# Scattered rows of a mixture-of-experts layer: GpSimd waits for each pair in batches 0 to 5

## The chip, the cores and the metric

One core of a Trainium2 chip runs the whole program. The metric is the device time of one execution in microseconds. The kernel before took 604.07 us as the median of three runs (603.26 to 605.38).

## What is computed

The reference is one transformer layer on 8 sequences of 256 tokens with 256 features: grouped-query attention with a distance bias and a layer norm, then a feed-forward layer of experts with a second layer norm.

```python
x = L0_attn_x
x = _layernorm(x + _L0_attn_ref(x, Wq, Wk, Wv, Wo), axis=-1)
...
w, idx = _gate(xf, gate_w)
c = jnp.zeros((T, E), xf.dtype).at[jnp.arange(T)[:, None], idx].add(w)
g = jnp.einsum('td,eid->tei', xf, w11)
u = jnp.einsum('td,eid->tei', xf, w33)
act = jax.nn.silu(g) * u
y = jnp.einsum('tei,te,edi->td', act, c, w22)
shared = jax.nn.silu(xf @ sw1.T) * (xf @ sw3.T) @ sw2.T
```

## The kernel before

The kernel has three stages. In the **attention stage** a loop over 8 batches of 256 tokens (two tiles of 128) runs on TensorE, ScalarE and VectorE. The queries and keys of a batch are split into a high and a low part, stored by SP to scratch memory (`store_qk`, L349 to L360) and read back in a packed layout (`pack`, L362 to L376), two batches ahead of their use. Beside a batch's attention VectorE does the layer norm of the batch before (`ln_apply`, which writes the rows at L1035) and the routing of the batch two back (`router`), which ends in the table `position` at L1118: for each token and each of its 6 experts, the row of the HBM array `routed` to which this token goes.

GpSimd then **scatters** the batch. `dispatch` (from L1318) waits for the batch two back on its own semaphore, fills in the row codes (L1321), waits for `position`, and issues 12 indirect DMAs (L1327): two tiles times 6 experts, each with 128 rows of 275 floats, 140.8 KB in all, one row per partition to an address of its own. All 12 of a batch raise `scattered[par]`, one semaphore for the even batches and one for the odd, by 16 each when they land. There are four row buffers, so `ln_apply` waits, before it writes a buffer, for the scatters of the batch four back. Nothing else in the attention stage waits for a scatter.

In the **middle**, TensorE computes the shared feed-forward layer (L631, L640) while SP and ScalarE load 12 MB of expert weights (`load_weights`, L335). SP then waits at L436, in order, for the pads, for all scatters of both semaphores, and at L437 for the slot table, and only then loads the sorted rows.

In the **expert stage** 128 slots of 128 sorted rows each run through the expert of the slot: SP loads `xg` from `routed` (L443), TensorE turns the rows (L682) and multiplies (L690, L706), GpSimd scatters the results (L1337). A last stage adds a token's six results and normalises.

The order of the work is written out by hand in each engine's program, with semaphores between them; GpSimd has no other work than `dispatch` for the 8 batches in turn and then the result scatters.

Of the kernel before, what the change touches and what calls it, by code (L numbers as in the profile page):

```python
# [29 lines left out]
BATCH, SEQ, DIM = 8, 256, 256  # L30
# [8 lines left out]
RGROUPS, TOPG, TOPK = 8, 4, 6  # L39
# [33 lines left out]
def need_apart(eng, semaphore, value, passed):  # L73


    need(eng, semaphore, value)
    if not isinstance(value, int):
        eng.sem_inc(passed, 1)
# [32 lines left out]
def build(nc, xT, x, wq, wk, wv, wo, bias, consts, gate_w, expert_weights, sw1, sw3, sw2, out):  # L111
    ctx, early = ExitStack(), ExitStack()
    with ctx:
# [3 lines left out]
        def sem(name):  # L117
            return ctx.enter_context(nc.semaphore(name))
# [158 lines left out]
        scattered = [sem(f"scattered{i}") for i in range(2)]  # L277
# [1029 lines left out]
        @block.gpsimd  # L1307
        def _(pool):
            pool.memset(empty[:, 0:DIM], 0.0).then_inc(pool_set_up, 1)
            pool.memset(empty[:, DIM:DIM + 1], float(NO_ROW)).then_inc(pool_set_up, 1)  # L1310
            pool.memset(empty[:, DIM + 1:ROW], 0.0).then_inc(pool_set_up, 1)
            pool.iota(codes[:], [[P * TOPK, TILES], [1, TOPK]], base=0, channel_multiplier=TOPK
                      ).then_inc(pool_set_up, 1)

            for i in range(ROW_BUFS):
                pool.memset(rows[i][:, :, AT_BASE:AT_BASE + 1], 0.0).then_inc(pool_set_up, 1)

            def dispatch(b, par, h):  # L1318

                need_apart(pool, scattered[par], 16 * 2 * TOPK * h, passed)  # L1320
                pool.tensor_copy(rows[b % ROW_BUFS][:, :, AT_CODE:AT_CODE + TOPK], codes[:, bass.ds(2 * b, 2), :]  # L1321
                                 ).then_inc(codes_copied, 1)
                need_apart(pool, gate_step, GATE_STEPS * b + GATE_STEPS, passed)
                need_apart(pool, codes_copied, b + 1, passed)
                for t in range(2):
                    for j in range(TOPK):
                        pool.indirect_dma_start(  # L1327
                            routed, bass.IndirectOffsetOnAxis(ap=position[b % ROW_BUFS][:, t, j:j + 1], axis=0),
                            rows[b % ROW_BUFS][:, t, :], None).then_inc(scattered[par], 16)

            pool.wait_ge(pool_set_up, 4 + ROW_BUFS)
            for b in range(BATCH):
                dispatch(b, b % 2, b // 2)

            def send(k, count):
                need_apart(pool, ey_ready[k], count, passed)
                pool.indirect_dma_start(  # L1337
                    expert_out, bass.IndirectOffsetOnAxis(ap=out_row[:, k:k + 1], axis=0),
                    ey[k], None, bounds_check=TOKENS * TOPK - 1, oob_is_err=False
                ).then_inc(ey_sent[k], 16)  # L1340

            with pool.Fori(0, SLOTS // UNROLL) as i:
                count = pool.snap(i + 1)
                for k in range(UNROLL):
                    send(k, count)
# [58 lines left out]
```

## Time and profile before

| | |
|---|---|
| median of 3 runs | 604.07 us |
| the profiled execution's own time | 605.21 us |
| its span, first to last instruction | 603.0 us |
| TensorE busy | 490.3 us (81%) |
| VectorE, ScalarE busy | 354.8 us (59%), 332.0 us (55%) |
| GpSimd busy | 221.9 us (37%) |
| the 96 scatters of L1327 on GpSimd | 93.4 us, 973 ns each |
| mean granted clock of TensorE | 0.921 |
| chain that ended last | PE 57%, DVE 16%, ACT 10%, DMA 8%, POOL 1% |

The profiled execution took 605.21 us, 1.14 us more than the median; 2.2 us of it lie outside the span. In the profile PE is TensorE, DVE is VectorE, ACT is ScalarE, POOL is GpSimd and SP is SyncE, and a q behind the name is the engine's queue. A busy time of GpSimd on an indirect DMA is the time in which it makes the transfer's descriptors, and not the time of the transfer, which is seen only in the packets of queue q0. All times are microseconds from the start of the span unless marked ns.

### The profile page before, as it was taken

The page shows a single profiled execution, that of the slowest core. Times are in us where ns is not written, and L with a number is a line of the kernel's source. Part 1 is how long each engine was busy: PE and PEld are TensorE (multiplying, and loading weights), DVE is VectorE, ACT ScalarE, POOL GpSimd, SP SyncE. Part 2 cuts the span into 40 slices and gives each one's busy share as a digit, 9 for nine tenths or more (in the row PEclk, how much of TensorE's full clock was granted, in tenths as well). Part 3 has the DMA queues.
Part 4 walks back from the last instruction along what each step waited for, and adds up shares of the span by engine and source line. Part 5 has one row for each costly group of instructions (what it writes and reads, how often), then busy time and mean ns, then how long its engine had stood idle before and what let it go on. Part 6 is the DMA issues. An engine that isn't in the chain of part 4 may idle for free.

```text
span 603.0 us, 11939 instructions
## 1 busy us (share of the span) xinstructions
PE 490.3 (81%) x2806; PEld 373.3 (62%) x2807; DVE 354.8 (59%) x1744; ACT 332.0 (55%) x1093; POOL 221.9 (37%) x244
## 2 busy tenths in 40 slices
PE   4276887877786876697989999999999999994873
PEld 3264665656665755444557777777777777772662
DVE  3045477787959788745535555555555555552596
ACT  1079687887868878321115555555555555553123
POOL 0000000435270716473604555555555555554000
PEclk9779888989889779887999999999999999998797
DMA  4777789779677613499633444444444445421992
GB/s 134 171 208 221 156 201 269 197 220 232 156 199 169 188 50 127 159 414 415 236 94 116 133 138 134 131 144 137 135 132 138 145 142 144 128 67 59 420 414 83
DMA packets 67991, 107.87 MB, mean 179 GB/s; under 512 B 9189, under 2 KB 55018, under 8 KB 66416
## 3 DMA queue, kind: packets, MB, share of 16 engines
q1 hardware_dynamic: 54016, 75.15, 44.3%
q0 software_dynamic: 10752, 26.13, 12.7%
q10 hardware_dynamic: 3184, 6.13, 2.8%
q8 instruction: 18, 0.29, 0.2%
q14 instruction: 21, 0.17, 0.1%
HBM read 64.03 MB, written 43.33 MB: 178 GB/s over the span
## 4 chain that ended last, share of the span: by engine, by line
PE 57%; DVE 16%; ACT 10%; DMA 8%; issue 6%; SPq 2%; POOL 1%; ACTq 0%; DVEq 0%; POOLq 0%
PE bank L690 19%; PE bank L706 10%; ACT probs L789 6%; PE bank L631 5%; PE bank L682 5%; PE bank L534 3%; DVE s_neg L967 3%; ACT pT L800 3%; PE bank L471 3%; PE bank L640 2%; DMA k_scratch<-k_lo 2%; DMA k_pack<-k_scratch 2%; PE bank L698 2%; DMA xt<-xT 1%; PE bank L517 1%
## 5 line engine op out<-in xcount | busy, mean ns | idle before, releaser
L1337 POOL DMA_INDIRECT expert_out<-ey_all,out_row x128 | 125.8, 983 | 124.2 <-ACT ey_all L892 70.7
L1327 POOL DMA_INDIRECT routed<-rows,position x96 | 93.4, 973 | 206.2 <-DVE position L1118 178.6
L690 PE MATMUL bank<-expert_w,xgT 128*128 x512 | 134.9, 386 | 10.6 <-issue 9.7
L789 ACT ACTIVATE probs<-s_neg,m_neg 128x128 f32<-128x128 f32 (+1 forms) x256 | 114.1, 454 | 44.0 <-DVE m_neg L967 43.8
L690 PEld LDWEIGHTS bank<-expert_w,xgT 128*128 128x128 f32 x512 | 87.1, 190 | 34.8 <-issue 21.1
L967 DVE CUSTOM_DVE_ANT_0 s_neg<-bank,bias_sb 128x128 f32<-128x128 f32 (+1 forms) x256 | 78.2, 352 | 50.1 <-PE bank L503 49.1
L1243 DVE SCALAR_TENSOR_TENSOR pick_of<-xg,slot_e 128x12 f32<-128x12 f32 x128 | 29.8, 233 | 107.4 <-ACT eg L886 103.1
L892 ACT ACTIVATE ey_all<-bank,pick 128x256 f32<-128x256 f32 x128 | 60.7, 474 | 56.2 <-PE bank L706 56.2
L706 PE MATMUL bank<-expert_w,eaT 128*128 x256 | 80.3, 395 | 2.7 <-DVE eaT L1264 1.8
L503 PE MATMUL bank<-k_pack,q_pack 128*128 128x256 f32 (+1 forms) x128 | 58.2, 463 | 12.3 <-DMA k_pack<-k_scratch 11.2
L886 ACT ACTIVATE eg<-bank 128x128 f32<-128x128 f32 x128 | 35.5, 278 | 49.4 <-PE bank L690 47.4
L517 PE MATMUL bank<-cst,probs 128*128 128x128 f32 x256 | 44.5, 302 | 20.8 <-ACT probs L789 20.2
L800 ACT ACTIVATE pT<-bank 128x512 f32<-128x512 f32 x96 | 56.5, 589 | 0.7 <-PE bank L517 0.7
L876 ACT ACTIVATE xgT<-bank 128x256 f32<-128x256 f32 x128 | 48.1, 376 | 9.3 <-PE bank L682 9.3
L517 PEld LDWEIGHTS bank<-cst,probs 128*128 128x128 f32 x256 | 31.7, 153 | 31.5 <-ACT probs L789 30.6
L789 ACT ACTIVATION_READ_ACCUMULATOR probs<-s_neg,m_neg 128x1 f32 x256 | 50.8, 198 | 0.0
L682 PE MATMUL bank<-cst,xg 128*128 128x128 f32 x256 | 48.7, 273 | 0.6 <-issue 0.6
L682 PEld LDWEIGHTS bank<-cst,xg 128*128 128x128 f32 x256 | 35.9, 141 | 13.6 <-issue 0.9
L706 PEld LDWEIGHTS bank<-expert_w,eaT 128*128 128x128 f32 x256 | 38.3, 189 | 9.1 <-issue 7.5
L520 PE MATMUL bank<-cst,probs 128*128 128x128 f32 x128 | 21.9, 297 | 19.5 <-ACT pT L800 19.4
L747 PE MATMUL bank<-expert_w,cst 128*128 128x256 f32 x96 | 26.8, 437 | 13.5 <-DMA expert_w<-expert_out 13.3
L1264 DVE COPY eaT<-bank 128x128 f32<-128x128 f32 x128 | 36.3, 284 | 1.2 <-PE bank L698 1.2
(155 smaller groups left out, 716.8 us busy)
## 6 DMA issues: line engine op xcount, KB each, us to landing
xg<-routed SPq DMA_DIRECT2D x128, 137.5 KB, 2.1
expert_w<-expert_out SPq DMA_DIRECT2D x16, 768.0 KB, 14.5
expert_w<-expert_weights SPq DMA_DIRECT2D x9, 1024.0 KB, 15.6
q_pack<-q_scratch SPq DMA_DIRECT2D x32, 256.0 KB
routed<-empty SPq DMA_DIRECT2D x8, 550.0 KB, 12.8
k_pack<-k_scratch SPq DMA_DIRECT2D x16, 256.0 KB
expert_w<-expert_weights ACTq DMA_DIRECT2D x3, 1024.0 KB, 17.3
xt<-xT SPq DMA_DIRECT2D x9, 256.0 KB, 8.7
```

The costliest lines, as they stand in the source:

```text
L503: pe.matmul(SCORES[u][:, 0:2 * n], q_pack[par][:, 2 * g + pair, P * qb:P * qb + P], k_pack[par][:, g, :, 0:n], start=True, stop=True).then ...
L517: last = pe.transpose(pb[:, at:at + P], probs[g % 2][qb][:, r, 0:P], ident)
L682: last = pe.transpose((KV_BANK, Q_BANK)[at % 2][:, P * c:P * c + P], xg[at][:, P * c:P * c + P], ident)
L690: last = pe.matmul(S_BANK[k % 2][:, 0:2 * INTER], xgT[k % 4][:, c, :], w13_sb[c][:, bass.ds(e, 1), :].rearrange("p a n -> p (a n)"), start ...
L706: pe.matmul(DOWN[at % 2][:, 0:DIM], eaT[at % 2][:], w2_sb[:, bass.ds(e, 1), :].rearrange("p a n -> p (a n)"), start=True, stop=True).then_ ...
L789: act.activation(probs[g % 2][qb][:, 2 * pair + r, :], s_neg[u][:, r, 0:n], ACT.Exp, bias=m_neg[:, u, r:r + 1], scale=-1.0, accum_out=row_ ...
L800: act.activation(dst.rearrange("p r t -> p (r t)"), T_BANK[(3 * g + j) % 2][:], ACT.Copy).then_inc(pt_copied, 1)
L876: act.activation(xgT[at % 4][:].rearrange("p c t -> p (c t)"), (KV_BANK, Q_BANK)[at % 2][:, 0:DIM], ACT.Copy).then_inc(xg_copied[at], 1)
L892: act.activation(ey[at], DOWN[at % 2][:, 0:DIM], ACT.Copy, scale=pick[:, at, 0:1]).then_inc(ey_ready[at], 1)
L967: dve.tensor_tensor_reduce(out=s_neg[u][:, r, 0:n], in0=SCORES[u][:, n * r:n * r + n], in1=bias_sb[:, REP * g + 2 * pair + r, SEQ - n:SEQ] ...
L1327: pool.indirect_dma_start(routed, bass.IndirectOffsetOnAxis(ap=position[b % ROW_BUFS][:, t, j:j + 1], axis=0), rows[b % ROW_BUFS][:, t, :] ...
L1337: pool.indirect_dma_start(expert_out, bass.IndirectOffsetOnAxis(ap=out_row[:, k:k + 1], axis=0), ey[k], None, bounds_check=TOKENS * TOPK - ...
```

## The change

GpSimd gets a wait after every second scatter of a batch, for batches 0 to 5. `dispatch` has a new argument `paced`, which is true for those batches. After the second, fourth and sixth scatter of the first tile, and after the second and fourth of the second tile, GpSimd waits until every scatter issued so far has landed: five waits a batch, 30 in all. After the last two of a batch there is no wait, and batches 6 and 7 keep their 12 in a row. No instruction is added to another engine, none is removed or moved, and the data are the same.

```diff
-            def dispatch(b, par, h):
+            def dispatch(b, par, h, paced):
...
                         pool.indirect_dma_start(
                             routed, bass.IndirectOffsetOnAxis(ap=position[b % ROW_BUFS][:, t, j:j + 1], axis=0),
                             rows[b % ROW_BUFS][:, t, :], None).then_inc(scattered[par], 16)
+                        if paced and j % 2 == 1 and (t == 0 or j < TOPK - 1):
+                            pool.wait_ge(scattered[par], 16 * (TOPK * (2 * h + t) + j + 1))
...
             for b in range(BATCH):
-                dispatch(b, b % 2, b // 2)
+                dispatch(b, b % 2, b // 2, b < BATCH - 2)
```

On GpSimd, at the first batch, the program's order is the following before; `scattered0` is the semaphore of the even batches.

```order
L1321 CAST rows<-codes 128x2x6 [waits pool_set_up]
L1327 DMA routed<-rows,position 69760x275 [waits codes_copied,gate_step]
L1327 DMA routed<-rows,position 69760x275 x11
L1321 CAST rows<-codes 128x2x6
L1327 DMA routed<-rows,position 69760x275 [waits codes_copied,gate_step]
```

Now the eleven scatters behind the first of the batch stand apart, every other one with a wait ahead of it:

```order
-L1327 DMA routed<-rows,position 69760x275 x11
+L1327 DMA routed<-rows,position 69760x275
+L1327 DMA routed<-rows,position 69760x275 [waits scattered0]
+L1327 DMA routed<-rows,position 69760x275
+L1327 DMA routed<-rows,position 69760x275 [waits scattered0]
+L1327 DMA routed<-rows,position 69760x275
+L1327 DMA routed<-rows,position 69760x275 [waits scattered0]
+L1327 DMA routed<-rows,position 69760x275
+L1327 DMA routed<-rows,position 69760x275 [waits scattered0]
+L1327 DMA routed<-rows,position 69760x275
+L1327 DMA routed<-rows,position 69760x275 [waits scattered0]
+L1327 DMA routed<-rows,position 69760x275
```

Nothing changed place; the third, fifth, seventh, ninth and eleventh scatter of the batch, and so the first cast and scatter of the next batch behind them, now stand behind a landing.

## Rows read from the trace of the kernel before

**Rows 1.** Timeline of GpSimd (start us, us, line, [idle before, releaser]).

```profile
112.25 1.14 POOL L1327 DMA_INDIRECT routed<-rows,position  x1 [110.44 <-DVE position L1118]
113.69 0.97 POOL L1327 DMA_INDIRECT routed<-rows,position  x1 [0.31 <-issue]
...
127.40 0.21 POOL L1321 CAST rows<-codes 128x12 f32<-128x12 int32 x1
139.71 0.99 POOL L1327 DMA_INDIRECT routed<-rows,position  x1 [12.10 <-DVE position L1118]
...
224.13 0.98 POOL L1327 DMA_INDIRECT routed<-rows,position  x1 [12.54 <-DVE position L1118]
...
246.66 1.07 POOL L1327 DMA_INDIRECT routed<-rows,position  x1 [7.32 <-DVE position L1118]
...
262.73 0.98 POOL L1327 DMA_INDIRECT routed<-rows,position  x1 [0.78 <-POOL rows L1321]
...
287.94 0.98 POOL L1327 DMA_INDIRECT routed<-rows,position  x1 [10.02 <-DVE position L1118]
...
301.97 0.97 POOL L1327 DMA_INDIRECT routed<-rows,position  x1 [0.30 <-issue]
```

**Rows 2.** Waits of SP's queue (us in total, times, longest us).

```profile
SPq L436 <- DMA routed<-rows,position: 34.0, 1, 34.0
```

**Rows 3.** Line L436, SP's wait for the scatters: when it let go.

```profile
L436 SPq EVENT_SEMAPHORE  x1: 17/17/17, 304.6 to 304.6; - x1
```

**Rows 4.** Timeline of SP: the first loads of sorted rows.

```profile
305.78 22.53 SPq L443 DMA_DIRECT2D xg<-routed  x14
```

**Rows 5.** Tile xg: its loads, from issue to landing.

```profile
DMA to landing us min/median/max: 2.0/2.1/3.6
```

**Rows 6.** Timeline of TensorE: the first turn of sorted rows.

```profile
313.42 0.63 PE L682 MATMUL bank<-cst,xg 128*128 128x128 f32 x4 [0.56 <-issue]
```

**Rows 7.** Line L1035, VectorE writes a row buffer: first and last.

```profile
L1035 DVE TENSOR_SCALAR rows<-resid,mv,small x16: 395/410/605, 79.7 to 261.8; 128x256 f32<-128x256 f32 x16
```

**Rows 8.** Timeline of VectorE: the last step of batch 4's routing.

```profile
223.68 0.17 DVE L1118 SCALAR_TENSOR_TENSOR position<-top_idx,rank 128x12 int32<-128x12 uint32 x1
```

**Rows 9.** The only DMA queue with packets from 139.71 to 145.9 us.

```profile
q1 hardware_dynamic: 1383, 1.33, 114.1%
```

**Rows 10.** GpSimd's DMA queue in the whole run (packets, MB, share of 16 engines).

```profile
q0 software_dynamic: 10752, 26.13, 12.7%
```

**Rows 11.** The same queue while batches 0, 1, 2, 4 and 5 are issued.

```profile
q0 software_dynamic: 459, 1.37, 28.4%
...
q0 software_dynamic: 433, 1.29, 26.3%
...
q0 software_dynamic: 458, 1.35, 26.3%
...
q0 software_dynamic: 528, 1.55, 29.6%
...
q0 software_dynamic: 371, 1.12, 19.2%
```

**Rows 12.** Line L335, loads of expert weights (ns min/median/max, first and last start us).

```profile
L335 SPq DMA_DIRECT2D expert_w<-expert_weights x9: 352/504/832, 250.4 to 270.1; - x9
L335 ACTq DMA_DIRECT2D expert_w<-expert_weights x3: 335/490/832, 271.1 to 272.3; - x3
...
DMA to landing us min/median/max: 5.9/16.5/22.4
```

**Rows 13.** Timeline of TensorE behind its wait for the last stage's rows.

```profile
560.52 5.49 PE L747 MATMUL bank<-expert_w,cst 128*128 128x256 f32 x12 [9.94 <-DMA expert_w<-expert_out]
...
566.31 2.75 PE L747 MATMUL bank<-expert_w,cst 128*128 128x256 f32 x12
```

**Rows 14.** That stretch by engine (PE, PEld, DVE, ACT, POOL busy; granted clock, DMA share).

```profile
560.50:565.80 5.30, 5.28 (x13) 4.21 (x13) 0.76 (x2) 0.00 (x0) 0.00 (x0) 0.50 1.02 423
```

**Rows 15.** Chain that ended last, 100 to 250 us, shares by line.

```profile
by line: ACT probs L789 20.5%; PE bank L534 9.3%; DVE s_neg L967 9.0%; ACT pT L800 9.0%; issue 6.2%; PE bank L471 4.5%; PE bank L517 4.1%; DVE chosen L1102 3.3%; PE bank L520 3.1%; PE bank L503 3.0%; PE bank L484 2.7%; PE bank L540 2.3%; AC
```

## Prediction

> **What bounds the kernel now.** I began with the chain that ended last: GpSimd carries 1% of it, so the change touches an engine with time to spare. The first question is how much. GpSimd's timeline gives it: a batch's 12 scatters take 127.40 - 112.25 = 15.15 us, batches become ready about 27.5 us apart (112.25, 139.71), and in between GpSimd idles 12.10 us, until VectorE has written `position` [rows 1]. The end is tighter: batch 5 starts at 246.66, batch 6 follows with only the 0.78 us behind its cast, batch 7 waits until 287.94, and the last scatter is issued at 301.97 [rows 1].
>
> The second question is who waits for a scatter. SP does, for 34.0 us [rows 2], until 304.6 [rows 3]; only then does it load sorted rows, at 305.78 [rows 4], and each load needs 2.1 us [rows 5]. So the first could be used at 304.6 + 1.18 + 2.1 = 307.9. TensorE comes from the shared layer and starts on them at 313.42 [rows 6]. The last landing can thus be **5.5 us late for nothing**; after that the expert stage moves with it, and with it the end. VectorE waits for scatters too, but four batches back, and writes its last row buffer at 261.8 [rows 7]; batch 3 has landed long before in the sum below.
>
> **The change, part by part.** Nothing is removed, and no DMA is issued twice or past another queue. Thirty waits are added on GpSimd. Queued behind each are the later scatters of the batch, then the cast and the scatters of the next batch, and in the end SP.
>
> *Two scatters:* 0.97 + 0.30 + 0.97 = 2.24 us from the start of one to the end of the next [rows 1]. *Start again after a wait:* `position` ends at 223.85 [rows 8], the scatter it releases starts at 224.13 [rows 1]: 0.28 us. *Batch to batch:* 0.78 idle and 0.20 for the cast, 0.98.
>
> *Landing, from the end of the second scatter.* This wait is not in the trace, so I bound it. From below by a quiet stretch: the last scatter ends at 302.94 and SP is let go at 304.6, **1.7 us**. From above by the worst stretch: from 139.71 to 145.9 the other queue's packets alone fill the engines [rows 9], though five scatters are issued there, the first of which ends at 140.70; if it then needs the quiet 1.7 it lands at 147.6, **6.9 us** after its end. A wait below zero is excluded, as a landing can't come ahead of its issue.
>
> For the value between, I count what is in flight. A scatter makes 48 packets (10752 [rows 10] over the 96 scatters of L1327 and the 128 of L1337), a batch 576. When the last scatter of batch 4 ends, 528 have moved [rows 11]: 48, one scatter, is still out, which at 1.27 us an issue is 1.27 us, against the 1.7 us measured to landing; so I add 0.4. Batches 3 and 7 give the same (528 and 529). Batch 0 has 117 packets out, 2.4 scatters, 3.1 us, **3.5** with the 0.4; batch 1 has 143, **4.2**; batch 2 has 118, **3.5**; batch 5, with the expert weights beside it, has 205, 4.3 scatters, 5.4 us, **5.8**. I take these: they are averages over the same traffic, while the two bounds are its extremes. They include each queue's own backlog, which two in flight would lessen; against that, a count of packets misses the slowest of the 16 engines, for which a wait does wait.
>
> A paced batch then costs 6 x 2.24 + 5 x (landing + 0.28) + 0.98 = 15.8 us + 5 landings. The floor of 1.7 gives 24.3, which still fits in 27.5. With the values above:
>
> - Batch 0: 33.3, from 112.25 to 145.6. Batch 1 was ready at 139.71 and starts late: 36.8, to 182.4. Batch 2: 33.3, to 215.7.
> - Batch 3, quiet: 24.3, to 240.0.
> - Batch 4, ready at 224.13: three quiet pairs of 2.24 + 1.7 + 0.28 = 4.22, to 252.7. The weights are issued from 250.4 on, the last at 272.3, and need a median of 16.5 to land [rows 12], so they fill the engines until about 289. Two pairs of 2.24 + 5.8 + 0.28 = 8.32, to 269.3; the last pair and the step to the next batch, 3.22: 272.5.
> - Batch 5, ready at 246.66: two pairs under the weights, to 289.2; three quiet ones, to 301.8; 3.22: 305.0.
> - Batches 6 and 7, not paced: 15.15 + 0.98, to 321.1; 15.15, to 336.3. Landed at 338.0, where it was 304.6.
>
> **The sum.** First rows are usable at 338.0 + 3.3 = 341.3 instead of 313.42: 27.9 us. TensorE now stands idle ahead of the expert stage. Where it did so before, for 9.94 us, the next 12 products took 5.49 us, the same 12 later 2.75 [rows 13], at a granted clock of 0.50 [rows 14], the lower level, 1.2 GHz: I add 2.7. Together 30.6 us on the profiled execution's 605.2: 635.8. That execution lay 1.1 above the median, so **635** against 604.07.
>
> **Rivals.**
>
> *Late only under the weights.* If two in flight see nearly the quiet 1.7 in batches 0 to 4, each takes 24.3 and keeps up: batch 4 ends at 248.4, and only batch 5 is long. One pair at 4.22, four at 8.32, 3.22: 289.1; batches 6 and 7 to 320.4, landed 322.1; rows usable at 325.4, 12.0 late, with 2.7 for the clock 14.7: **619**. For it speaks that batches 3 and 4 are quiet; against it that the engines are full for the first 6 us of batch 1 with one scatter in flight or five [rows 9].
>
> *Hidden altogether.* If a landing takes 1.7 under the weights too, batch 5 ends at 272.7, batch 7 starts at 288.8 instead of 287.94, and the 0.9 us vanish in the 5.5: **604**, no change that a measurement of this kernel can tell (about 0.3%). The turning point is a mean landing under the weights of some 3 us. The trace speaks against it: 205 packets are out at batch 5's end, where a quiet batch has 48 [rows 11]. The Trainium skill ("DMA: Bandwidth & Descriptors", section "Queues, rings and completion order") says that a DMA engine takes turns between the queues it has work for, a packet at a time. By that rule a scatter would pass other traffic after a packet of it, and this rival would be the forecast; that no scatter packet moved for 6.2 us while five scatters were issued [rows 9] disagrees with it.
>
> *Faster.* Fewer scatters in flight leave the engines to the queries' and keys' round trip. Place: the attention stage, batches 0 to 2. Price: q0 held 28.4% of the engines over 15.15 us [rows 11], 4.3 us a batch, 12.9 in three: 592 with the median's 1.1 off, if the late scatters cost nothing. It decides only if a product waits for a packed transfer there; the chain from 100 to 250 us names ACT, PE and DVE lines and no DMA among its leading shares [rows 15].
>
> *Still slower.* With 6.9 in batches 0 and 1 (50.3 each, to 212.9), batch 2 falls into quiet time (to 237.2), batch 3 ends at 269.7 with two waits under the weights, batch 4 at 306.4 with three, batch 5 at 330.7, and the last landing is at 363.7: 53.6 + 2.7 more, **660**.
>
> **How the numbers follow.** Forecast, GpSimd behind from batch 0 on, roughly 622 to 650: 0.62. Late only under the weights, 612 to 622: 0.18. Still slower, above 650: 0.12. Hidden: 0.06. Faster: 0.02. The range of 8 in 10 goes from 612, the lower edge of the weights case (each tenth of a microsecond a landing moves it by 0.4), to 658, just short of the worst. Slower is 0.62 + 0.18 + 0.12 = 0.92, within 0.3% 0.06, faster 0.02.
>
> **What would show it.** Right: GpSimd's scatters of batches 0 to 5 in pairs, with idle times ended by the landing of `routed`, some 1.7 us in batch 3 and 5 to 6 under the weights; waits for `position` gone from batch 1 on; L436 let go near 338; TensorE idle for over 20 us ahead of L682, and its first slots at the lower clock. Each step fails by itself: if batch 4 starts at 224.1 the landings of batches 0 to 2 were taken too long; if batch 5 needs under 30 us, those under the weights. The forecast as a whole is wrong if L436 lets go before 310, or if the attention stage gets shorter.

## The result and the profile after

The changed kernel takes **644.36 us** (median of 10 runs, 640.68 to 646.97) against 604.51 us of the kernel before, a ratio of 1.065 with a 95% interval of 1.062 to 1.069. The profiled execution took 647.29 us, 2.9 above the median, with a span of 645.1 us: 42.1 us more than the span before, where the medians differ by 39.9.

The waits of GpSimd (line waited for: us in total, times, longest us) now look like this. All 30 new waits are there, 3.9 us each on average, and the waits for `position` are gone but for the first batch: GpSimd has no other wait for VectorE in the attention stage. A wait stands on the semaphore of the batch's own parity, so at the first pair of a batch the last two scatters of the batch before may still be out: up to four are in flight there, and two at the other pairs.

```profile
POOL routed L1327 <- DMA routed<-rows,position: 117.8, 30, 7.8
POOL routed L1327 <- DVE position L1118: 108.5, 1, 108.5
```

The timeline of GpSimd shows batch 0 pair by pair, then the first scatter of batch 1 and of batches 3 to 6, with one wait of batch 3 and two of batch 4, and the last scatter; it answers to [rows 1].

```profile
110.31 1.14 POOL L1327 DMA_INDIRECT routed<-rows,position  x1 [108.50 <-DVE position L1118]
...
115.28 0.97 POOL L1327 DMA_INDIRECT routed<-rows,position  x1 [2.56 <-DMA routed<-rows,position]
...
124.63 0.97 POOL L1327 DMA_INDIRECT routed<-rows,position  x1 [7.12 <-DMA routed<-rows,position]
...
133.40 0.97 POOL L1327 DMA_INDIRECT routed<-rows,position  x1 [6.53 <-DMA routed<-rows,position]
...
140.82 0.97 POOL L1327 DMA_INDIRECT routed<-rows,position  x1 [5.18 <-DMA routed<-rows,position]
...
149.79 0.97 POOL L1327 DMA_INDIRECT routed<-rows,position  x1 [6.73 <-DMA routed<-rows,position]
...
153.03 0.98 POOL L1327 DMA_INDIRECT routed<-rows,position  x1 [0.78 <-DVE g_eq L1068]
...
223.76 0.98 POOL L1327 DMA_INDIRECT routed<-rows,position  x1 [0.78 <-POOL rows L1321]
...
232.72 0.97 POOL L1327 DMA_INDIRECT routed<-rows,position  x1 [1.75 <-DMA routed<-rows,position]
...
248.92 0.98 POOL L1327 DMA_INDIRECT routed<-rows,position  x1 [0.78 <-DVE e_one L1053]
...
257.45 0.97 POOL L1327 DMA_INDIRECT routed<-rows,position  x1 [6.29 <-DMA routed<-rows,position]
...
281.86 0.97 POOL L1327 DMA_INDIRECT routed<-rows,position  x1 [7.75 <-DMA routed<-rows,position]
...
291.59 0.98 POOL L1327 DMA_INDIRECT routed<-rows,position  x1 [0.78 <-POOL rows L1321]
...
314.99 0.98 POOL L1327 DMA_INDIRECT routed<-rows,position  x1 [0.78 <-POOL rows L1321]
...
344.97 0.96 POOL L1327 DMA_INDIRECT routed<-rows,position  x1 [0.30 <-issue]
```

The reader should see two things. Every batch from the second on starts 0.78 us behind its cast, so the engine has no idle time left between batches. Against the kernel before it is 13.3 us late at batch 1, 27.4 at batch 3 and 44.9 at batch 5; only the quiet batch 3 gives back 2.6 us. And the price of one and the same wait goes from 1.75 us in the quiet batch 3 to 7 us in batch 0 and 7.75 in batch 4.

SP's line L436 (ns, then when it let go) answers to [rows 3], the first load of sorted rows to [rows 4], and TensorE's first turn of rows and first product to [rows 6].

```profile
L436 SPq EVENT_SEMAPHORE  x1: 17/17/17, 347.6 to 347.6; - x1
```

```profile
348.77 22.89 SPq L443 DMA_DIRECT2D xg<-routed  x15
```

```profile
351.00 0.66 PE L682 MATMUL bank<-cst,xg 128*128 128x128 f32 x2 [40.34 <-DMA xg<-routed]
...
353.25 2.07 PE L690 MATMUL bank<-expert_w,xgT 128*128 x4 [0.53 <-issue]
```

SP's wait for the scatters ends 43.0 us later than before, at 347.6 instead of 304.6. TensorE, which had been ready, stands idle for 40.34 us, and the first turn of rows starts at 351.00 instead of 313.42, **37.6 us** later; the other 5.4 us are the time that the loaded rows had waited for TensorE before. From the first turn to the last product of L690 it is 236.5 us (587.5, the last start, less 351.00), where it was 232.8 (546.2 less 313.42): 3.7 more. The remaining 0.8 lies behind that product. 37.6 + 3.7 + 0.8 = 42.1.

The first 5 us of the expert stage run at the lower clock. The table by stretch (PE, PEld, DVE, ACT, POOL busy; granted clock, DMA share, GB/s) shows 0.50, which is 1.2 GHz, after the idle time.

```profile
351.00:356.00 5.00, 4.09 (x12) 2.74 (x13) 0.25 (x2) 1.26 (x4) 0.00 (x0) 0.50 0.52 137
```

The chain that ended last has taken in what was off it before: GpSimd had 1% of it and has 6%, and the landing of `routed` is a part of its own.

```profile
PE 45%; DMA 19%; DVE 11%; issue 7%; SPq 6%; POOL 6%; ACT 5%; ACTq 0%; DVEq 0%; POOLq 0%
PE bank L690 19%; PE bank L706 10%; DMA routed<-rows,position 7%; POOL routed L1327 6%; DMA k_scratch<-k_lo 5%; PE bank L682 4%; DMA k_pack<-k_scratch 3%; ACT probs L789 3%; PE bank L534 3%; PE bank L698 2%; SPq L406 2%; DVE s_neg L967 2%; PE bank L471 2%; DMA xt<-xT 2%; ACT pT L800 1%
```

The attention stage itself neither lost nor won. From the first scatter to the first load of weights it is 248.7 - 110.31 = 138.4 us; before it was 250.4 - 112.25 = 138.2. The loads of weights by SP, as in [rows 12]:

```profile
L335 SPq DMA_DIRECT2D expert_w<-expert_weights x9: 353/457/822, 248.7 to 268.5; - x9
```

### The profile page after: what moved, and what is told of

The parts are those of the page before. It is cut to its first block, busy times and chain, and to the rows that moved or that the text cites. A ratio compares the mean times of both kernels' runs of the same rounds, so it can differ in the third digit from the quotient of the medians.

```text
span 645.1 us, 11939 instructions
## 1 busy us (share of the span) xinstructions
PE 489.6 (76%) x2806; PEld 371.4 (58%) x2807; DVE 355.7 (55%) x1744; ACT 332.2 (52%) x1093; POOL 221.6 (34%) x244
## 4 chain that ended last, share of the span: by engine, by line
PE 45%; DMA 19%; DVE 11%; issue 7%; SPq 6%; POOL 6%; ACT 5%; ACTq 0%; DVEq 0%; POOLq 0%
PE bank L690 19%; PE bank L706 10%; DMA routed<-rows,position 7%; POOL routed L1327 6%; DMA k_scratch<-k_lo 5%; PE bank L682 4%; DMA k_pack<-k_scratch 3%; ACT probs L789 3%; PE bank L534 3%; PE bank L698 2%; SPq L406 2%; DVE s_neg L967 2%; PE bank L471 2%; DMA xt<-xT 2%; ACT pT L800 1%
## 5 line engine op out<-in xcount | busy, mean ns | idle before, releaser
L1327 POOL DMA_INDIRECT routed<-rows,position x96 | 93.2, 970 | 249.5 <-DMA routed<-rows,position 117.8
L690 PE MATMUL bank<-expert_w,xgT 128*128 x512 | 137.2, 391 | 10.5 <-issue 10.2
L690 PEld LDWEIGHTS bank<-expert_w,xgT 128*128 128x128 f32 x512 | 88.7, 193 | 35.4 <-issue 21.4
L706 PE MATMUL bank<-expert_w,eaT 128*128 x256 | 80.7, 397 | 2.7 <-DVE eaT L1264 1.8
L682 PE MATMUL bank<-cst,xg 128*128 128x128 f32 x256 | 50.0, 277 | 40.7 <-DMA xg<-routed 40.7
L517 PE MATMUL bank<-cst,probs 128*128 128x128 f32 x256 | 42.7, 293 | 22.6 <-ACT probs L789 22.1
L517 PEld LDWEIGHTS bank<-cst,probs 128*128 128x128 f32 x256 | 30.6, 149 | 32.6 <-ACT probs L789 31.8
L520 PE MATMUL bank<-cst,probs 128*128 128x128 f32 x128 | 21.5, 292 | 20.0 <-ACT pT L800 19.9
```

The lines of the kernel that those rows point to most:

```text
L517: last = pe.transpose(pb[:, at:at + P], probs[g % 2][qb][:, r, 0:P], ident)
L682: last = pe.transpose((KV_BANK, Q_BANK)[at % 2][:, P * c:P * c + P], xg[at][:, P * c:P * c + P], ident)
L690: last = pe.matmul(S_BANK[k % 2][:, 0:2 * INTER], xgT[k % 4][:, c, :], w13_sb[c][:, bass.ds(e, 1), :].rearrange("p a n -> p (a n)"), start ...
L706: pe.matmul(DOWN[at % 2][:, 0:DIM], eaT[at % 2][:], w2_sb[:, bass.ds(e, 1), :].rearrange("p a n -> p (a n)"), start=True, stop=True).then_ ...
L1327: pool.indirect_dma_start(routed, bass.IndirectOffsetOnAxis(ap=position[b % ROW_BUFS][:, t, j:j + 1], axis=0), rows[b % ROW_BUFS][:, t, :] ...
```

## The experiments

The **theory**: the waits make GpSimd, whose queue is in order, slower than the batches come; a wait costs a landing, and a landing is long where other transfers move beside it, the packed queries and keys in batches 0 to 2 and the weights from 249 us on; what can't be won back in the idle time of later batches goes to the end. The main **rival**: each wait has its share of the loss, 40 us over 30 waits, wherever it stands.

### Which batches: only 0 to 2, only 3 to 5

```diff
-                dispatch(b, b % 2, b // 2, b < BATCH - 2)
+                dispatch(b, b % 2, b // 2, b < 3)
```

> Only batches 0 to 2 wait for their pairs; 3 to 7 issue 12 in a row. Theory (the waits make GpSimd late, and an unpaced batch of 16 us in a period of 27.5 wins the time back): batch 3 starts near 224 as in the changed kernel, batch 4 near 240, batch 5 near 256, batch 6 near 272, batch 7 with its own position near 288; SP's wait for the scatters ends near 303 to 306 and the time is that of the kernel before, 602 to 607 us. Rival (every wait costs the end its share, 40 us over 30 waits): 15 waits cost 20 us, 624 us.

Measured: 605.12 us, ratio 1.003 (0.999 to 1.006). The 15 waits take 62.8 us of GpSimd's time, more than half of what all 30 take in the changed kernel, and cost nothing. The timeline of GpSimd shows the first scatters of batches 3, 4 and 7:

```profile
218.04 0.98 POOL L1327 DMA_INDIRECT routed<-rows,position  x1 [0.78 <-POOL rows L1321]
...
234.04 0.99 POOL L1327 DMA_INDIRECT routed<-rows,position  x1 [0.78 <-DVE top_idx L1085]
...
288.53 0.98 POOL L1327 DMA_INDIRECT routed<-rows,position  x1 [7.32 <-DVE position L1118]
```

Batch 3 is late as in the changed kernel; each batch of 16 us then wins back some 11 of the 27.5, and batch 7 waits for VectorE again, with 7.32 us to spare. L436 lets go at 305.2. The rival's 624 is excluded.

```diff
-                dispatch(b, b % 2, b // 2, b < BATCH - 2)
+                dispatch(b, b % 2, b // 2, 3 <= b < BATCH - 2)
```

> Only batches 3 to 5 wait for their pairs. Theory: batch 3 starts with its own position near 195 and is done by 224, batch 4 takes 24 to 25 us, to 249, and batch 5 then stands wholly under the weights and takes some 42 us as batch 4 did in the changed kernel, to 291; batches 6 and 7 to 323, SP's wait ends near 325, 23 us sooner than in the changed kernel: 619 to 625 us, also what the rival form of the prediction (late only under the weights) gave. If the lateness of batches 0 to 2 is not what pushes batch 4 under the weights: still 640 or more.

Measured: 623.45 us, ratio 1.034 (1.032 to 1.037). The 15 waits take 52.4 us, less than those of the run above, and cost 19. The starts of batches 3 to 6:

```profile
197.97 0.98 POOL L1327 DMA_INDIRECT routed<-rows,position  x1 [14.03 <-DVE position L1118]
...
226.59 0.98 POOL L1327 DMA_INDIRECT routed<-rows,position  x1 [0.78 <-DVE score L1055]
...
251.16 1.02 POOL L1327 DMA_INDIRECT routed<-rows,position  x1 [0.78 <-DVE g_idx L1064]
...
293.83 0.98 POOL L1327 DMA_INDIRECT routed<-rows,position  x1 [0.78 <-POOL rows L1321]
```

Batch 4 takes 24.6 us; batch 5, under the weights, 42.7, and behind it there are only two batches to win time back. So the two halves are not two shares of a sum: the first alone costs nothing that can be measured, the second alone 19 us, both together 40. The first half's part is to push batch 4 from its quiet place into the weights: it starts at 248.92 in the changed kernel (240.51 in a second profile of it, below) instead of 226.59.

### Fewer waits: after every fourth scatter

```diff
-                        if paced and j % 2 == 1 and (t == 0 or j < TOPK - 1):
+                        if paced and (t, j) in ((0, 3), (1, 1)):
```

> Batches 0 to 5 wait after the fourth and the eighth scatter instead of after every second: 12 waits instead of 30. Theory: a batch takes 16 us plus two landings, 20 us quiet and 28 to 30 under load, which fits in the period of 27.5 or nearly; batch 5 is done by 273 to 276, the last landing comes at 306 to 309 instead of 304.6, and the slack of 5.5 us hides it: 603 to 608 us. Rival (share of 1.3 us a wait): 620 us.

Measured: 604.48 us, ratio 1.001 (0.999 to 1.003). GpSimd waits 54.5 us at 12 places, about as much as in the run before that cost 19 us. The two waits of batch 5 are among the long ones:

```profile
255.27 0.97 POOL L1327 DMA_INDIRECT routed<-rows,position  x1 [6.58 <-DMA routed<-rows,position]
...
265.55 0.97 POOL L1327 DMA_INDIRECT routed<-rows,position  x1 [5.49 <-DMA routed<-rows,position]
```

Batch 6 starts at 271.32, as forecast, and SP's wait ends at 304.1, not at 306 to 309: in this execution there was no lateness left for the slack to hide. A long landing does no harm by itself. Harm comes when the waits of a batch no longer fit in its period and no later batch has the time to make it good.

### What the landings wait for: no packed reads, and weights held back

```diff
-                if two_ahead:
-                    pack(b + 2, par)
...
-                pe.wait_ge(qk_packed[par], 96 * (h + 1))
+                pe.wait_ge(qk_packed[par], 96)
...
```

Two more lines go with it: SP's own waits for the packs end at the count that is reached, and SP waits for the last stores before it loads the weights. The kernel leaves out the packed reads of batches 2 to 7, so its output is not the layer's; only its timing is of use.

> The changed kernel, but SP reads no packed queries and keys back from scratch memory for batches 2 to 7: their scores are computed from the packs of batches 0 and 1. All else is issued as before. Theory (the long landings of batches 0 to 2 are those behind the packed reads): the idle times of GpSimd in batches 0 to 2 fall from 5 to 7 us to 2 to 4, batch 3 starts with its own position, batch 5 falls under the weights instead of batch 4, and the time is 616 to 627 us. Rival (the landings are long because of the stores, or of GpSimd itself): batches 0 to 2 as before, 640 to 647 us.

Measured: 625.34 us, ratio 1.038 (1.035 to 1.041), some 19 us less than the changed kernel. The waits sum to 95.3 us instead of 117.8. From the timeline (the lines are numbered one lower here): the waits of batch 0, then the first scatters of batches 1, 4, 5 and 6.

```profile
116.75 0.97 POOL L1326 DMA_INDIRECT routed<-rows,position  x1 [2.40 <-DMA routed<-rows,position]
...
120.77 0.97 POOL L1326 DMA_INDIRECT routed<-rows,position  x1 [1.78 <-DMA routed<-rows,position]
...
124.93 0.97 POOL L1326 DMA_INDIRECT routed<-rows,position  x1 [1.92 <-DMA routed<-rows,position]
...
133.90 0.97 POOL L1326 DMA_INDIRECT routed<-rows,position  x1 [6.72 <-DMA routed<-rows,position]
...
141.82 0.98 POOL L1326 DMA_INDIRECT routed<-rows,position  x1 [0.81 <-DVE position L1117]
...
228.11 0.98 POOL L1326 DMA_INDIRECT routed<-rows,position  x1 [0.78 <-DVE g_score L1056]
...
252.49 0.98 POOL L1326 DMA_INDIRECT routed<-rows,position  x1 [0.78 <-DVE g_idx L1063]
...
294.74 0.98 POOL L1326 DMA_INDIRECT routed<-rows,position  x1 [0.78 <-POOL rows L1320]
```

The second and the third wait fall from 7.12 and 6.53 us to 1.78 and 1.92, and batch 1 finds its `position` just written. But one or two waits a batch stay long, 6.72 us here, from 127.2 to 133.9, behind SP's stores of queries and keys and its load of the next tokens, which SP's timeline shows issued from 123.37 to 128.28 with nothing behind them until 134.24. Batch 3 starts at 203.59, directly behind its cast and not with its own `position`, as had been expected. So the theory was right on the packs and left out other transfers; that it is these is read from their place and was not tried by a run of its own. Batch 5, not 4, falls under the weights, and the time is about that of the run with batches 3 to 5 alone.

```diff
-            load_weights(sp, 0)
-            load_weights(sp, 1)
             keep_x1(BATCH - 1, 1)
+            sp.wait_ge(scattered[1], 16 * 2 * TOPK * 3)
+            load_weights(sp, 0)
+            load_weights(sp, 1)
             load_weights(sp, 2)
...
-            load_weights(act, W_GROUPS - 1)
             shared_silu(1, 1)
             for tb in (2, 3):
                 for m in range(2):
                     shared_silu(tb, m)
+            load_weights(act, W_GROUPS - 1)
```

> The changed kernel, with the expert weights loaded only after batch 5's scatters have all landed but for the last even ones: SP keeps the last rows first, then waits for batches 1, 3 and 5 and loads; ScalarE issues its part behind its last shared activation. Theory (the weights make batch 4's waits long): batches 4 and 5 take 24 to 25 us each, batch 5 is done near 298, the last scatter is issued near 331 and lands, beside the weights, near 336, SP's wait ends near 337 instead of 348: 632 to 641 us, unless the weights themselves come too late. Rival (batch 4's waits are long for another reason): batch 4 42 us as before, the weights start near 315, and the time is 650 us or more.

Measured: 632.49 us, ratio 1.046 (1.037 to 1.054), 10 to 12 us less than the changed kernel though its weights come 43 us later. The first scatters of batches 4, 5 and 6 (lines one higher):

```profile
244.21 0.98 POOL L1328 DMA_INDIRECT routed<-rows,position  x1 [0.78 <-POOL rows L1322]
...
267.67 0.98 POOL L1328 DMA_INDIRECT routed<-rows,position  x1 [0.78 <-POOL rows L1322]
...
291.71 0.98 POOL L1328 DMA_INDIRECT routed<-rows,position  x1 [0.78 <-POOL rows L1322]
```

Batch 4 takes 23.5 us instead of 42.7. All five of its waits are between 1.75 and 1.93 us in the stretch in which the changed kernel waits 4.3 to 7.75. So the weights are the cause of those. Part of the price only moves: the last scatter's issue ends at 322.7, now beside the weights, and SP's wait for it ends at 333.2, 10.5 us later, where it was 1.7 us in the kernel before and in the changed one.

### Two more batches with waits

```diff
-                dispatch(b, b % 2, b // 2, b < BATCH - 2)
+                dispatch(b, b % 2, b // 2, True)
```

> All eight batches wait for their pairs. Theory (once GpSimd is behind for good, a wait goes to the end in full, and its price is the landing of its own stretch): batches 6 and 7 come after the weights, in a quiet stretch, and take 24 us each instead of 16: 16 us more than the changed kernel, 658 to 663 us. Rival (each wait has the mean price of the changed kernel's 30, about 4 us of idle time): 10 waits of 4 less the 0.3 us of an issue gap each, 37 us more, 680 us.

Measured: 657.28 us, ratio 1.087 (1.079 to 1.095). That is 0.7 us under the range expected, and far from the rival's 680. The first scatters of batches 6 and 7, and SP's wait:

```profile
310.31 0.98 POOL L1327 DMA_INDIRECT routed<-rows,position  x1 [0.78 <-POOL rows L1321]
...
333.73 0.98 POOL L1327 DMA_INDIRECT routed<-rows,position  x1 [0.78 <-POOL rows L1321]
```

```profile
L436 SPq EVENT_SEMAPHORE  x1: 17/17/17, 357.9 to 357.9; - x1
```

From batch 6's start to the end of SP's wait it is 47.6 us, in the changed kernel 347.6 - 314.99 = 32.6. The 15.0 more are two batches of 23.4 us instead of 16.0: each quiet wait puts 1.8 us in the place of a gap of 0.30. Here, where nothing is left to win time back, a wait goes to the end in full.

### The clock at the start of the expert stage

```diff
+            for _ in range(162):
+                pe.matmul(Q_BANK[:, 0:256], ident, x_sum[:, 0, :], start=True, stop=True)
             for k in range(2):
                 turn_rows(k, Turn(pe, 0), 0)
```

> The changed kernel, with 162 products of the identity and a kept row tile (some 37 us of TensorE at the higher clock, their result is not used) between the shared layer and the expert stage, where TensorE would stand idle. Theory (3.7 us of the loss are the expert stage's start at the lower clock): the first four products of L690 take 1.1 us instead of 2.1, and the time is 639 to 642 us. Rival (the clock costs nothing here, the slots wait for rows): 643 to 646 us.

Measured: 673.54 us, ratio 1.111 (1.102 to 1.120). The experiment missed its mark: each product takes two passes, 324 in all, and the rows had to wait for TensorE. For the question it still serves, since the expert stage now begins behind a busy engine:

```profile
310.82 70.17 PE L738 MATMUL bank<-x_sum,cst 128*128 128x256 f32 x324 [0.61 <-DVE x_sum L1173]
380.83 0.60 PE L682 MATMUL bank<-cst,xg 128*128 128x128 f32 x4
381.98 1.12 PE L690 MATMUL bank<-expert_w,xgT 128*128 x4 [0.56 <-ACT xgT L878]
```

The first four products take 1.12 us instead of 2.07, and from the first turn of rows to the last product of L690 (613.8) it is 233.0 us: the 232.8 of the kernel before, not the 236.5 of the changed one, 3.5 us less. The other profiles give the same picture with some spread. The same stretch takes 232.7 to 233.8 us in the four profiles in which TensorE comes from work (the kernel before, waits in batches 0 to 2, every fourth, 162 products), and 235.3 to 236.5 in the seven in which it comes from 4.69 us of idle time or more. The means are 233.1 and 235.9: the idle start costs the expert stage **2.9 us** on average, in which a wait of some 0.4 us for the second load of rows is contained. A second run with fewer products was to show it in the time:

```diff
-            for _ in range(162):
+            for _ in range(78):
```

> As the kernel with 162 products, with 78: there each product took two passes of 0.217 us, so that TensorE was busy for 70 us, to 380.8, and not for 37, and the rows waited for it. 78 take 34 us, to 344.6, about when the rows come. Theory (the lower clock costs 3.5 us): 2 to 3.5 us less than the changed kernel run beside it. Rival: the same as the changed kernel.

> The changed kernel again, beside the other: 641 to 647 us, and idle times of GpSimd with the same sum, 110 to 120 us, spread otherwise over the waits.

Measured: 644.35 us with the products, ratio 1.063 (1.058 to 1.069), and 642.16 us for the changed kernel beside it, ratio 1.063 (1.058 to 1.068). No gain, and by the timeline hardly a warm start either: the products ended at 347.4 and the rows came 4.69 us later. The first turn of rows still ran at a granted clock of 1.00 and took 0.44 us, where it took 0.66 in the changed kernel. From 353.0 us on the granted clock was 0.50, and the second turn and the first products were as slow as in the changed kernel.

```profile
352.05 0.44 PE L682 MATMUL bank<-cst,xg 128*128 128x128 f32 x2 [4.69 <-DMA xg<-routed]
353.12 0.69 PE L682 MATMUL bank<-cst,xg 128*128 128x128 f32 x2 [0.64 <-DMA xg<-routed]
354.31 2.07 PE L690 MATMUL bank<-expert_w,xgT 128*128 x4 [0.49 <-issue]
```

As a test of the time it is inconclusive; the 2.9 us rest on the stretches compared above. The repeated kernel shows how far its own executions differ, in the sum of its waits and in the first scatter of batch 4:

```profile
POOL routed L1327 <- DMA routed<-rows,position: 110.0, 30, 9.1
```

```profile
240.51 0.98 POOL L1327 DMA_INDIRECT routed<-rows,position  x1 [0.78 <-POOL rows L1321]
```

Its profiled execution took 638.28 us with waits of 110.0 us, the first one 647.29 with 117.8. The waits differ by 7.8 us, the times by 9.0: between these two executions most of the difference is where the pairs happened to meet the other transfers. Batch 4 starts 8.4 us sooner here, and only three of its waits, 5.9 to 6.2 us, and the first of batch 5, 9.12, are long; SP's wait ends at 340.7 instead of 347.6.

## Why the prediction was right, and where it was off

The forecast was 635 us with a range of 612 to 658; 644.36 lies within it, and the mechanism was the one forecast. One term of the sum, the landing in batch 0, was too small in every profile. By its steps:

- **Who waits.** Right. L436 let go at 347.6 and TensorE started 3.4 us later; in the prediction 338.0 and 3.3. The slack of 5.5 us was 5.4. In the run with waits in batches 0 to 2, which moved the last landing by 0.6 us, the time stayed.
- **The fixed prices** were right: 2.24 us for two scatters, 0.98 from batch to batch, and 24.3 for a quiet batch (25.2 measured in batch 3, 23.4 in batch 5).
- **The landings under load: too small in this profile.** Taken off the 0.28 us of starting again, the five waits of a batch had a mean landing of 5.3 us in batch 0, where the prediction took 3.5, 5.1 in batch 1 (4.2), 2.7 in batch 2 (3.5), 1.9 in batch 3 (1.7). The waits of batches 0 to 3 sum to 80.7 us instead of 70.1, by which batch 4 starts at 248.92 instead of 240.0, the first scatter being 1.9 us earlier.
- **Batch 4** was to have three quiet pairs and two under the weights. It started as the weights did, and all five waits were under them, at a mean landing of 5.4 us (taken: 5.8). Batch 5, for which two such pairs were reckoned, came after them, with waits of 1.74 to 1.94 us. Over all 30 waits the sum is 117.9 us, the prediction's 106.3: 11.6 more, of which the 1.9 of the earlier start leave 9.7; the last landing is 9.6 us later than forecast.
- **The clock** was taken at 2.7 us and measured at 2.9 on average, 3.7 between the two kernels' profiles.

How much of this is the forecast's error and how much the one execution? The profiled execution, 647.29 us, was the slowest of the changed kernel. Batches 0 to 2 have the same waits in seven profiles (the changed kernel twice, waits in batches 0 to 2, in all batches, weights held, 162 and 78 products). Their mean landing is 4.5 to 5.3 us in batch 0, 3.5 to 5.3 in batch 1 and 2.6 to 3.8 in batch 2. In the second profile of the changed kernel the waits of batches 0 to 3 sum to 71.2 us, batch 4 starts at 240.51 and the last landing comes at 340.7, close to the forecast's 70.1, 240.0 and 338.0. So the step that was mis-sized throughout is the landing of batch 0, 3.5 us in the prediction and 4.5 at the least; in batches 1 and 2 the count of packets in flight met the mean within the spread.

That it met the mean is in part luck. Of the 105 waits of batches 0 to 2 in these profiles only four take between 3.0 and 4.5 us, where the prediction, with a landing and the 0.28, put them all (3.8 to 4.5). The others are short, under 3, or long, 4.6 to 8.2, as they meet the other transfers. The upper bound of 6.9 us on a landing was passed too, by 7.5 in batch 1 here and 8.8 in batch 5 of the second profile. The count takes the moment at which a scatter's packets have moved on average, and a wait ends with the last of them. The prediction named this and put it against the lighter traffic of two in flight, as if the two would cancel. That the last packets lag was to be read in the trace of before: its DMA queues from 130.9 to 134.5 us, over 3.5 us after the last scatter of batch 0 had been issued, still show

```profile
q0 software_dynamic: 15, 0.04, 5.0%
```

the last of them at about 133.9, 6.5 us after that issue had ended. Those of batch 1 move past 162 us, over 7.3 us after 154.71. Why batch 0 has more long waits than batch 2 the runs don't show.

Of the rivals, *late only under the weights* is what happens with the waits of batches 3 to 5 alone, and nearly so without packed reads: 623.45 and 625.34 us, where it gave 619. *Hidden altogether* takes fewer waits: 604.48 us with every fourth. That rival was drawn from a rule of the Trainium skill ("DMA: Bandwidth & Descriptors", section "Queues, rings and completion order"): a DMA engine takes turns between the queues it has work for, a packet at a time. The trace after agrees that both queues move at once, and shows at what rate: from 118.5 to 123.5 us, within the wait of 7.12 us in batch 0, its queues show

```profile
q1 hardware_dynamic: 1220, 1.18, 90.0%
q0 software_dynamic: 90, 0.26, 18.3%
```

that is some 13 packets of the other queue for one of the scatters' queue q0. So a scatter does not stand still here, as it did at [rows 9], but it does not pass the other traffic after one packet of it either: the wait is 7.12 us where it is 1.7 to 1.9 in quiet. How the packets counted in the profile compare with those of the rule no run here shows. *Faster* found no support: the attention stage is as long as before, and as long again, 250.7 - 111.9 = 138.8 us, where the packed reads are left out altogether. The price given for it is 1 us off: 604.07 less 12.9 is 591.

No version tried beats the kernel before: the two that match it, 605.12 and 604.48 us, have intervals that hold 1.

## What to carry to other kernels

A wait on an engine that has idle time is paid from that idle time, period by period, so the question is not how long the waits are but whether they fit in the period in which they stand, and whether a later period can make good what didn't fit; here 54 to 63 us of waits cost nothing in two runs, and 52 us cost 19 in another. To price a wait for a DMA, don't take the quiet landing: here the same wait took 1.75 us in one place and 7.75 in another. A wait ends with its slowest packet, and the lateness of one wait decides which traffic the next one meets, so the sum has a spread of its own: 110.0 and 117.8 us in two executions of one kernel. Where an engine stands idle ahead of a long stage, add its slower start at the lower clock, here 2.9 us.

## What was not expected of the hardware

Fewer scatters in flight did not make the long landings short. With 12 issued in a row, packets of batch 0 moved until 6.5 us after the last issue had ended, and those of batch 1 for over 7.3 us. With a wait at each pair, seven of the ten waits of batches 0 and 1 still took 5.2 to 7.8 us. How an engine chooses between its queues the runs don't show; why no packet of a scatter moved for the first 6.2 us of batch 1 before [rows 9], while both queues moved in the wait after, stays open.

The clock of TensorE fell just behind a short pause, and not within it. In the run with 78 products the engine was busy at the higher level, a granted clock of 1.00, until 347.4 us and idle for 4.69. The first turn of rows, at 352.05, was still at 1.00; from 353.0 us on the granted clock was 0.50, and the first products of the expert stage took 2.07 us, as after 40 us of idle time.
